# A decoder layer on eight cores: where the expert tiles of a mixture of experts get their routing weights

## The chip, the cores and the metric

The kernel runs on all 8 NeuronCores of one Trainium2 chip. Each core takes two of the sixteen batches (2 x 128 rows of 256 numbers) through the whole layer, and no core talks to another. The metric is the time of the slowest core in microseconds, the median of several runs; a smaller one is better.

A core has five engines with a queue each: PE (TensorE, matrix products), DVE (VectorE), ACT (ScalarE), POOL (GpSimd) and SP (SyncE, which here issues most of the DMA transfers). They meet at semaphores alone. PSUM, where PE writes, has eight banks of 512 floats per partition.

## The reference

```python
x = _layernorm(x + attn(x))
x = _layernorm(x + xattn(x, ctx_2048))
x = _layernorm(x + ffn(x))
...
def _moe(x2d, Wg, Wu, Wd, cw):
    g = jnp.einsum('th,ehi->eti', x2d, Wg)
    u = jnp.einsum('th,ehi->eti', x2d, Wu)
    a = jax.nn.silu(g) * u * cw.T[:, :, None]
    return jnp.einsum('eti,eih->th', a, Wd)
...
cw_large = jnp.zeros((T, NUM_EXPERTS), x.dtype).at[rows, sel].add(w)
cw_small = jnp.zeros((T, NUM_CHUNK), x.dtype).at[rows, sel // GROUP].add(w)
large = _moe(x, Wg, Wu, Wd, cw_large)
small = _moe(x, cWg, cWu, cWd, cw_small)
return (large + SMALL_SCALE * small).reshape(B, S, H)
```

The change lies in the last part, `ffn`. A router gives each row of x four of 32 experts and a weight for each. Every expert is computed for every row, and its hidden values are multiplied by the row's weight for that expert (`cw`, zero for most). There are 32 experts with 96 hidden units, and 16 smaller "chunks" with 128, whose weight is the sum over two experts times 0.05.

## The kernel before

The program runs three stages in order: attention (A), cross attention (L and B), and the experts (C, `stage_c`). In C the hidden units of all experts lie behind each other and are cut into 40 tiles of 128: tiles 0 to 23 hold the experts (a tile of 128 crosses from one expert of 96 units to the next), 24 to 39 hold one chunk each. The hidden units stand on the partitions, the core's 256 rows of x on the free axis.

The products are kept near full float32: each operand is split in a high part that PE takes exactly and a low part that holds the rest, and three products (high by high, high by low, low by high) stand for one. So for a tile t

- SP loads its weights (`e_raw`, 384 KB) eight tiles ahead; a buffer is free once its tile is split;
- ACT makes the high part (L1315), POOL the low part (L1299, from tile 3), three tiles ahead of PE;
- PE does `up(t)`, 12 products for the gate and the up half (L1505 to L1507);
- ACT takes silu of the gate half (L1342), DVE multiplies it by the up half: `gate(t)`, L1396;
- PE does `weights(t)`, one product (L1514) of a selection table `sel` with the routing weights `cwT`, which puts into PSUM (`bank_c`), on each of the 128 partitions, the weight row of the expert to which that partition belongs; `sel` is loaded once, 20 KB per partition, in stage B;
- DVE multiplies the two: `hidden(t)`, L1447; ACT takes the high part (L1353), DVE the low part (L1449);
- PE does `down(t)`, six products (L1522 to L1524), which add up over all tiles.

The order of each engine's instructions is written out by hand. Each of 42 steps does `up(t)`, the hidden product of a tile one to three behind, and `down` of the tile before that; up to step 12 `up` and `gate` stand ahead of the hidden work (`early`), from step 13 on behind it, and the distance is then one tile:

```python
behind = 3 if t < 8 else 2 if t < 12 else 1
...
early = [t < 13 for t in range(STEPS)]
hidden_in = [range(hidden_after(t - 1), hidden_after(t)) for t in range(STEPS)]
summed_in = [range(0)] + hidden_in[:-1]
```

`weights(t)` waits for `hidden(t - 1)`, since both use one half of `bank_c`.

Of the kernel before, what the change touches and what calls it, by code (L numbers as in the profile page):

```python
# [20 lines left out]
P = 128  # L21
# [1194 lines left out]
GATED = 4  # L1216


def late_buffers(sb):
# [3 lines left out]
    e.sel = sb("sel", [P, TILES * P], F32R)  # L1223
# [11 lines left out]
def stage_c(nc, a, sem, sb, banks, xres, stats, ident, norm, e, a_done, B):  # L1235
# [15 lines left out]
    w_first = sem("e_w_first")  # L1251
    w_high, w_ready, tile_done, sum_ready = sem("e_w_high"), sem("e_w_ready"), sem("e_tile_done"), sem("e_sum_ready")
# [137 lines left out]
    def vector(dve):  # L1390
        link = chains["dve"].link

        def gate(t):
            dve.wait_ge(silu_ready, t + 1)
            dve.wait_ge(u_ready, t + 1)
            dve.tensor_tensor(gated[t % GATED][:], sg[t % 2][:], bank_u[t % 2][:, 0:NT], ALU.mult).then_inc(gated_ready, 1)  # L1396

# [38 lines left out]

        for b in range(1, NB):
# [48 lines left out]
    def tensor(pe):  # L1486
# [78 lines left out]
def layout(inputs):  # L1565
# [50 lines left out]
    sel = np.zeros((TILES, 2, 2, NE, P), f)  # L1616
    for t in range(TILES):
        for i in range(P):
            if t < E_TILES:
                sel[t, 0, :, (t * P + i) // EH, i] = 1  # L1620
            else:
                c = ((t - E_TILES) * P + i) // CH
                sel[t, 1, :, c * NE // NCH:(c + 1) * NE // NCH, i] = 1
    out["sel"] = sel.reshape(TILES, P, P).transpose(1, 0, 2).reshape(P, TILES * P)
# [16 lines left out]
```

## Time and profile before

| | |
|---|---|
| median of three runs | 293.15 us (292.78 to 293.24) |
| the profiled execution, its own time | 292.65 us |
| its span, first to last instruction, slowest core | 290.8 us |
| spans of the eight cores | 289.0 to 290.8 us |
| PE busy | 239.9 us (82%) |
| DVE, ACT, POOL busy | 190.7, 189.8, 164.0 us |
| chain of work that ended last, PE's share | 51% |

The experts' products begin at 188.1 us and end at 285.6 us. What the profile calls busy on PE counts overlapping products; how far apart two products start says what each holds PE's queue for. The 1.85 us between the span and the execution's own time lie outside of the traced instructions. Times in the rows are microseconds from the start of the span unless they are in ns; core 2 is the slowest core.

### The profile page before, as it was taken

Reading aid. Unit: us, or ns where it says so; the run is one execution under the profiler, and the core shown is the slowest. Engines: PE = TensorE matmul, PEld = TensorE weight load, DVE = VectorE, ACT = ScalarE, POOL = GpSimd, SP = SyncE. Lnnn points to the kernel's source line nnn. Section 1 sums busy time; section 2 is a strip of 40 time slices with the busy share of each in tenths; the row PEclk is TensorE's granted clock in tenths of the full one; section 3 lists DMA queues with packets and bytes.
Section 4 is the critical chain, followed back from the end, with each engine's and each line's share of the span. In section 5 each row is a group of like instructions: output and inputs, shape, how many; then the busy total and the mean of one; then the engine's idle time right before and its main releaser. Section 6 shows DMA issues by size and latency. Waiting matters only on the chain.

```text
span 290.8 us, 4948 instructions; the slowest of 8 cores (289.0 to 290.8 us)
## 1 busy us (share of the span) xinstructions
PE 239.9 (82%) x1560; PEld 204.7 (70%) x1560; DVE 190.7 (66%) x565; ACT 189.8 (65%) x535; POOL 164.0 (56%) x199
## 2 busy tenths in 40 slices
PE   3779986394788998999999566599898999999991
PEld 1356653173577777878787443498898999999991
DVE  1668776987655677787877687575545555555554
ACT  1289983436789989989889852076564665566620
POOL 3195004257355795786767321159864988888722
PEclk9989999668699999999999985569999999999998
DMA  4534800228960609324002101317735476551001
GB/s 107 126 143 112 181 0 0 72 108 215 264 217 0 219 0 349 125 106 75 0 0 43 31 1 55 110 51 179 199 117 164 123 200 169 173 167 42 0 2 36
DMA packets 11147, 31.13 MB, mean 107 GB/s; under 512 B 2545, under 2 KB 4338, under 8 KB 10482
## 3 DMA queue, kind: packets, MB, share of 16 engines
q1 hardware_dynamic: 9280, 19.53, 23.5%
q0 software_dynamic: 1296, 11.01, 13.5%
q10 hardware_dynamic: 546, 0.27, 0.3%
q8 instruction: 13, 0.21, 0.3%
q14 instruction: 12, 0.10, 0.1%
HBM read 32.65 MB, written 0.26 MB: 113 GB/s over the span
## 4 chain that ended last, share of the span: by engine, by line
PE 51%; ACT 19%; DVE 17%; POOL 6%; issue 4%; DMA 1%; POOLq 0%; ACTq 0%; DVEq 0%
PE bank L1505 7%; PE bank L1506 7%; PE bank L1507 7%; ACT sb_probs L266 4%; PE bank L1146 3%; ACT sb_normed L901 3%; PE bank L1522 3%; PE bank L1524 3%; PE bank L1523 3%; PE bank L1084 3%; ACT sb_b_probs L929 2%; PE bank L1085 2%; PE bank L1514 2%; PE bank L1156 2%; ACT sb_normed L907 2%
## 5 line engine op out<-in xcount | busy, mean ns | idle before, releaser
L1299 POOL TENSOR_TENSOR sb_e_wl<-sb_e_raw,sb_e_wh 128x768 fp32r<-128x768 f32 x37 | 69.0, 1872 | 24.4 <-ACT sb_e_wh L1315 24.4
L1505 PE MATMUL bank<-sb_x_h,sb_e_wh 128*128 128x256 f32 x160 | 46.0, 288 | 0.0
L1506 PE MATMUL bank<-sb_x_h,sb_e_wl 128*128 128x256 f32 x160 | 45.8, 286 | 0.0
L1507 PE MATMUL bank<-sb_x_l,sb_e_wh 128*128 128x256 f32 x160 | 45.7, 286 | 0.0
L1353 ACT ACTIVATE sb_e_hid_h<-bank 128x256 fp32r<-128x256 f32 x40 | 15.4, 385 | 33.3 <-DVE bank L1447 31.1
L1315 ACT ACTIVATE sb_e_wh<-sb_e_raw 128x768 fp32r<-128x768 f32 x40 | 33.7, 844 | 0.0
L1505 PEld LDWEIGHTS bank<-sb_x_h,sb_e_wh 128*128 128x128 f32 x160 | 31.3, 196 | 0.0
L1506 PEld LDWEIGHTS bank<-sb_x_h,sb_e_wl 128*128 128x128 f32 x160 | 31.2, 195 | 0.0
L1507 PEld LDWEIGHTS bank<-sb_x_l,sb_e_wh 128*128 128x128 f32 x160 | 31.2, 195 | 0.0
L851 POOL TENSOR_TENSOR sb_b_probs<-sb_b_probs,sb_b_precip 128x256 f32<-128x256 f32 x32 | 19.8, 639 | 19.3 <-DVE sb_b_precip L992 19.3
L1449 DVE TENSOR_TENSOR sb_e_hid_l<-bank,sb_e_hid_h 128x256 fp32r<-128x256 f32 x40 | 17.0, 425 | 19.5 <-ACT sb_e_hid_h L1353 19.5
L1084 PE MATMUL bank<-sb_w,sb_xq_h 128*128 128x512 f32 (+1 forms) x64 | 24.9, 401 | 5.4 <-DVE sb_xq_l L759 5.4
L969 DVE BATCH_NORM_STATS2 sb_b_st<-bank 128x6 f32<-128x128 f32 x96 | 22.0, 285 | 10.8 <-PE bank L1085 7.5
L165 POOL TENSOR_SCALAR sb_ln_veps<-sb_ln_mv 128x1 f32<-128x1 f32 x8 | 3.1, 384 | 44.7 <-DVE sb_ln_mv L170 44.6
L929 ACT ACTIVATE sb_b_probs<-bank,sb_b_negmax 128x128 f32<-128x128 f32 x64 | 23.0, 393 | 8.0 <-DVE sb_b_negmax L987 8.0
L901 ACT ACTIVATE sb_normed<-bank,sb_b_nbias,sb_b_nrstd 128x128 f32<-128x128 f32 x64 | 24.2, 476 | 4.3 <-POOL sb_b_nbias L844 4.3
L1447 DVE TENSOR_TENSOR bank<-sb_e_gated,bank 128x256 f32<-128x256 f32 x40 | 17.1, 428 | 11.5 <-PE bank L1514 11.5
L843 POOL TENSOR_TENSOR sb_b_nrstd<-sb_b_nvar,sb_b_minus_half 128x6 f32<-128x6 f32 x16 | 22.9, 1430 | 1.3
L1522 PE MATMUL bank<-sb_e_wh,sb_e_hid_h 128*128 128x256 f32 x80 | 22.8, 285 | 0.8 <-DVE sb_e_hid_l L1449 0.8
L1396 DVE TENSOR_TENSOR sb_e_gated<-sb_e_sg,bank 128x256 f32<-128x256 f32 x40 | 16.9, 422 | 9.5 <-PE bank L1507 6.8
L1146 PE MATMUL bank<-sb_b_pT,sb_vv 128*128 128x256 f32 x64 | 18.3, 411 | 5.6 <-ACT sb_b_pT L935 5.5
L1085 PE MATMUL bank<-sb_w,sb_xq_l 128*128 128x512 f32 (+1 forms) x64 | 22.7, 372 | 0.0
(196 smaller groups left out, 674.5 us busy)
## 6 DMA issues: line engine op xcount, KB each, us to landing
sb_e_raw<-w_tiles SPq DMA_DIRECT2D x40, 384.0 KB, 3.5
sb_w<-w_pairs POOLq DMA_DIRECT2D x4, 1536.0 KB, 8.8
sb_sel<-sel POOLq DMA_DIRECT2D x1, 2560.0 KB, 11.3
sb_wc_raw<-wc_pairs SPq DMA_DIRECT2D x4, 512.0 KB, 5.3
sb_wp<-wproj_pairs POOLq DMA_DIRECT2D x4, 512.0 KB, 8.8
sb_xT<-xT SPq DMA_DIRECT2D x1, 256.0 KB, 4.1
sb_w_o<-w_oT SPq DMA_DIRECT2D x1, 256.0 KB, 3.1
sb_xres<-x SPq DMA_DIRECT2D x1, 256.0 KB, 4.7
```

Source lines behind the costliest of these rows:

```text
L843: link(pool.tensor_tensor(nrstd[:, s], nvar[:, s], e.minus_half[:], ALU.pow))
L901: ins = act.activation(normed[:, s, i, :], bank_q[s][:, i * XD:(i + 1) * XD], ACT.Identity, bias=nbias[:, s, i:i + 1], scale=nrstd[:, s, i ...
L929: ins = act.activation(probs[:, s, i, :], bank_s[s][:, i * P:(i + 1) * P], ACT.Exp, bias=negmax[:, s, i:i + 1], accum_out=psum_[:, s, i:i ...
L1084: pe.matmul(out, e.x_h[:, b, kind, c, :], w8[gp % 2][:, c, cols], start=(c == 0), stop=False)
L1085: mm = pe.matmul(out, e.x_l[:, b, kind, c, :], w8[gp % 2][:, c, cols], start=False, stop=(c == KC - 1))
L1146: mm = pe.matmul(bank_s[s][:, g * XH * P:(g + 1) * XH * P], vv[h % 3][:, g, :], pT[:, s, g * XH:(g + 1) * XH, :].rearrange("p h t -> p (h ...
L1299: pool.tensor_tensor(w_l[k][:], e.raw[t % RAWS][:], w_h[k][:].bitcast(F32), ALU.subtract).then_inc(w_ready, 1)
L1315: act.activation(w_h[k][:], e.raw[t % RAWS][:], ACT.Copy).then_inc(w_high, 1)
L1505: pe.matmul(bank[:, 0:NT], w_h[k][:, col], e.x_h[:, c, :], start=(c == 0), stop=False)
L1506: pe.matmul(bank[:, 0:NT], w_l[k][:, col], e.x_h[:, c, :], start=False, stop=False)
L1507: mm = pe.matmul(bank[:, 0:NT], w_h[k][:, col], e.x_l[:, c, :], start=False, stop=(c == KC - 1))
L1522: pe.matmul(out, hid_h[p][:, own(b)], wd_h, start=(t == 0), stop=False)
```

## The change

From tile 13 on (`DIRECT`) the selection product is gone. The routing weights are brought into a table `cw_full` with 48 columns (32 experts, and 16 chunks already summed and scaled: `whole_rows`, three DVE instructions after the first hidden product). In front of the selection product of tile 4 (`ROWS_AT`) PE transposes it, DVE copies the 48 rows of 256 to SBUF, and SP writes them to a small DRAM tensor. From there SP loads, for each tile from 13 on, the row of its expert onto the partitions that belong to it, one row of 1 KB to 32, 64, 96 or 128 partitions, into one of six buffers `cw_spread` (`SPREAD`). A tile of the experts takes two such transfers, a chunk's one. The hidden product reads that buffer, and the gate product of these tiles writes to the two halves of `bank_c`, which are free by then. The selection table has 13 tiles.

```diff
+DIRECT, SPREAD, ROWS_AT = 13, 6, 4
...
+    def spread(sp, d):
+        if d == DIRECT:
+            sp.wait_ge(rows_kept, 1)
+            sp.dma_start(rows_dram, e.cw_rows[:]).then_inc(rows_stored, 16)
+            sp.wait_ge(rows_stored, 16)
+        if d >= DIRECT + SPREAD:
+            sp.wait_ge(hid_ready, d - SPREAD + 1)
+        for lo, hi, row in runs(d):
+            sp.dma_start(e.cw_spread[d % SPREAD][lo:hi, :], rows_dram[row:row + 1, :].to_broadcast([hi - lo, NT])).then_inc(cw_loaded[d % SPREAD], 16)
+
...
             sp.dma_start(e.raw[t % RAWS][:], a["w_tiles"][t]).then_inc(w_loaded[t % RAWS], 16)
+            if t - RAWS >= DIRECT:
+                spread(sp, t - RAWS)
+        for d in range(TILES - RAWS, TILES):
+            spread(sp, d)
...
+        def gated_at(t):
+            return gated[t % GATED][:] if t < DIRECT else bank_c[:, part(t)]
...
+        def whole_rows():
+
+            pairs = e.cw_full[:, :, 0:NE].rearrange("p b (c two) -> p b c two", two=2)
+            small = e.cw_full[:, :, NE:NE + NCH]
+            link(dve.tensor_copy(e.cw_full[:, :, 0:NE], route_psum["prob"]))
+            dve.tensor_tensor(small, pairs[:, :, :, 0], pairs[:, :, :, 1], ALU.add).then_inc(rows_summed, 1)
+            dve.wait_ge(rows_summed, 1)
+            dve.tensor_scalar(small, small, CHUNK_SCALE, None, ALU.mult).then_inc(rows_ready, 1)
...
-            dve.wait_ge(c_ready, d + 1)
-            dve.tensor_tensor(bank_hid[:, part(d)], gated[d % GATED][:], bank_c[:, 0:NT], ALU.mult).then_inc(hid_ready, 1)
+            if d < DIRECT:
+                dve.wait_ge(c_ready, d + 1)
+                weight = bank_c[:, 0:NT]
+            else:
+                dve.wait_ge(cw_loaded[d % SPREAD], spreads(d))
+                weight = e.cw_spread[d % SPREAD][:]
+            if d == ROWS_AT:
+                dve.wait_ge(rows_turned, 1)
+                dve.tensor_copy(e.cw_rows[:], bank_c[0:NE + NCH, NT:2 * NT]).then_inc(rows_kept, 1)
+            dve.tensor_tensor(bank_hid[:, part(d)], gated_at(d), weight, ALU.mult).then_inc(hid_ready, 1)
...
+            if t == ROWS_AT:
+                pe.wait_ge(rows_ready, 1)
+                for b in range(NB):
+                    mm = pe.transpose(bank_c[0:NE + NCH, NT + b * T:NT + (b + 1) * T], e.cw_full[:, b, :], ident[:])
+                mm.then_inc(rows_turned, 1)
...
-                weights(d)
+                if d < DIRECT:
+                    weights(d)
```

SP's queue shows the new transfers. Before, from the load of tile 11 on, there are only the weight loads, each behind the low part of the tile eight before it:

```order
L1273 DMA sb_e_raw<-w_tiles 128x768 [waits e_w_ready] x29
L1276 DMA out<-sb_xres 128x256 [waits n_normed] x2
```

Now the same place holds the copy to DRAM and the spreads; the first rows here begin with the loads of tiles 11 to 21, and behind them stand the spreads of tiles 13 to 15 (each in two pieces of a tile's partitions):

```order
L1300 DMA sb_e_raw<-w_tiles 128x768 [waits e_w_ready] x11
L1287 DMA cw_rows_dram<-sb_cw_rows 48x256 [waits cw_rows_kept]
L1292 DMA sb_cw_spread<-cw_rows_dram 64x256 [waits cw_rows_stored]
L1292 DMA sb_cw_spread<-cw_rows_dram 64x256
L1300 DMA sb_e_raw<-w_tiles 128x768 [waits e_w_ready]
L1292 DMA sb_cw_spread<-cw_rows_dram 32x256
L1292 DMA sb_cw_spread<-cw_rows_dram 96x256
L1300 DMA sb_e_raw<-w_tiles 128x768 [waits e_w_ready]
L1292 DMA sb_cw_spread<-cw_rows_dram 96x256
L1292 DMA sb_cw_spread<-cw_rows_dram 32x256
```

The load of tile 22 now stands behind the landing of the copy and the issues of the first spread, and every later load up to that of tile 39 behind a spread.

DVE's queue at the change from tile 12 to tile 13 reads before (a hidden product, its low part, the gate product of the next tile; `bank3` is `bank_c`, `bank2` holds the hidden values):

```order
L1447 TENSOR_TENSOR bank2<-sb_e_gated0,bank3 128x256 [waits c_ready,gated_ready]
L1449 TENSOR_TENSOR sb_e_hid_l0<-bank2,sb_e_hid_h0 128x256 [waits h_high]
L1396 TENSOR_TENSOR sb_e_gated1<-sb_e_sg1,bank7 128x256 [waits u_ready,silu_ready]
L1447 TENSOR_TENSOR bank2<-sb_e_gated1,bank3 128x256 [waits c_ready,gated_ready]
L1449 TENSOR_TENSOR sb_e_hid_l1<-bank2,sb_e_hid_h1 128x256 [waits h_high]
```

and now:

```order
L1498 TENSOR_TENSOR bank2<-sb_e_gated0,bank3 128x256 [waits c_ready,gated_ready]
L1500 TENSOR_TENSOR sb_e_hid_l0<-bank2,sb_e_hid_h0 128x256 [waits h_high]
L1430 TENSOR_TENSOR bank3<-sb_e_sg1,bank7 128x256 [waits u_ready,silu_ready]
L1498 TENSOR_TENSOR bank2<-bank3,sb_cw_spread1 128x256 [waits cw_loaded1,gated_ready]
L1500 TENSOR_TENSOR sb_e_hid_l1<-bank2,sb_e_hid_h1 128x256 [waits h_high]
```

The order is the same; the hidden product of tile 13 waits for a transfer where it waited for a product, and the two operands have changed their places.

PE's queue from the end of one `down` to the next `up` holds, before, in each of the steps from 14 on:

```order
L1523 MATMUL bank<-sb_e_wl,sb_e_hid_h 128x256
L1524 MATMUL bank<-sb_e_wh,sb_e_hid_l 128x256
L1514 MATMUL bank<-sb_cwT,sb_sel 128x256 [waits hid_ready]
L1505 MATMUL bank<-sb_x_h,sb_e_wh 128x256 [waits silu_ready,e_w_ready]
L1506 MATMUL bank<-sb_x_h,sb_e_wl 128x256
```

and now:

```order
L1581 MATMUL bank<-sb_e_wl,sb_e_hid_h 128x256
L1582 MATMUL bank<-sb_e_wh,sb_e_hid_l 128x256
L1558 MATMUL bank<-sb_x_h,sb_e_wh 128x256 [waits silu_ready,e_w_ready]
L1559 MATMUL bank<-sb_x_h,sb_e_wl 128x256
```

One product of 19 is gone, and with it PE's wait for the hidden product.

## Rows read from the trace of the kernel before

**Rows 1.** One stretch: busy us (count) of PE, PEld, DVE, ACT, POOL; clock, DMA share, GB/s

```profile
231.00:260.00 29.00, 29.00 (x247) 29.00 (x246) 16.35 (x39) 17.82 (x39) 24.36 (x13) 1.00 0.65 185
```

**Rows 2.** Timeline of PE: start, duration, line, out<-in, shape, count

```profile
273.81 0.28 PE L1514 MATMUL bank<-sb_cwT,sb_sel 128*128 128x256 f32 x1
...
276.07 0.28 PE L1514 MATMUL bank<-sb_cwT,sb_sel 128*128 128x256 f32 x1
```

**Rows 3.** Waits, 190 to 291 us: who <- whom: total us, times, longest

```profile
DVE bank L1447 <- PE bank L1514: 11.5, 27, 0.7
```

**Rows 4.** Timeline at the end, tile 39; in brackets idle time ahead and releaser

```profile
282.37 0.42 DVE L1396 TENSOR_TENSOR sb_e_gated<-sb_e_sg,bank 128x256 f32<-128x256 f32 x1
...
283.21 0.43 DVE L1447 TENSOR_TENSOR bank<-sb_e_gated,bank 128x256 f32<-128x256 f32 x1 [0.42 <-PE bank L1514]
...
284.57 0.39 PE L1522 MATMUL bank<-sb_e_wh,sb_e_hid_h 128*128 128x256 f32 x1 [0.76 <-DVE sb_e_hid_l L1449]
```

**Rows 5.** Timeline of the first steps: a small DVE operation, transposes, gate products

```profile
194.38 0.23 DVE L1431 CAST sb_cw_stack<-bank 128x64 fp32r<-128x64 f32 x1
...
196.26 0.38 PE L1490 MATMUL bank<-sb_ident,sb_cw_stack 128*128 128x128 f32 x2
...
201.54 0.42 DVE L1396 TENSOR_TENSOR sb_e_gated<-sb_e_sg,bank 128x256 f32<-128x256 f32 x1 [0.85 <-PE bank L1507]
...
206.02 0.42 DVE L1396 TENSOR_TENSOR sb_e_gated<-sb_e_sg,bank 128x256 f32<-128x256 f32 x1 [0.60 <-PE bank L1507]
206.36 0.42 DVE L1447 TENSOR_TENSOR bank<-sb_e_gated,bank 128x256 f32<-128x256 f32 x1
```

**Rows 6.** SP's issues; then issues by line: count, KB, us to landing

```profile
5.90 0.38 SPq L233 DMA_DIRECT2D sb_w_o<-w_oT  x1
6.32 0.47 SPq L234 DMA_DIRECT2D sb_b_o<-b_o  x1
...
sb_w_o<-w_oT SPq DMA_DIRECT2D x1, 256.0 KB, 3.1
...
sb_b_o<-b_o SPq DMA_DIRECT2D x1, 128.0 KB, 4.3
```

**Rows 7.** The same two transfers on core 0, by line

```profile
L233 SPq DMA_DIRECT2D sb_w_o<-w_oT x1: 378/378/378, 5.9 to 5.9; - x1
...
DMA to landing us min/median/max: 3.6/3.6/3.6
...
L234 SPq DMA_DIRECT2D sb_b_o<-b_o x1: 468/468/468, 6.4 to 6.4; - x1
...
DMA to landing us min/median/max: 5.8/5.8/5.8
```

**Rows 8.** Weight loads issued from 72.9 to 75.9 us: count, first and last issue, landing

```profile
L1273 SPq DMA_DIRECT2D sb_e_raw<-w_tiles x5: 487/707/913, 72.7 to 75.7; - x5
...
DMA to landing us min/median/max: 9.4/9.8/10.3
```

**Rows 9.** Loads of tiles 21 to 23; hidden products of tiles 13 and 31

```profile
216.97 4.79 SPq L1273 DMA_DIRECT2D sb_e_raw<-w_tiles  x3
...
224.99 0.43 DVE L1447 TENSOR_TENSOR bank<-sb_e_gated,bank 128x256 f32<-128x256 f32 x1
...
265.19 0.43 DVE L1447 TENSOR_TENSOR bank<-sb_e_gated,bank 128x256 f32<-128x256 f32 x1 [0.42 <-PE bank L1514]
```

**Rows 10.** Timeline of the engines behind the hidden product of tile 16

```profile
231.39 0.43 DVE L1447 TENSOR_TENSOR bank<-sb_e_gated,bank 128x256 f32<-128x256 f32 x1 [0.42 <-PE bank L1514]
...
231.85 0.39 ACT L1353 ACTIVATE sb_e_hid_h<-bank 128x256 fp32r<-128x256 f32 x1 [0.86 <-DVE bank L1447]
...
232.27 0.42 DVE L1449 TENSOR_TENSOR sb_e_hid_l<-bank,sb_e_hid_h 128x256 fp32r<-128x256 f32 x1 [0.45 <-ACT sb_e_hid_h L1353]
...
233.32 1.87 POOL L1299 TENSOR_TENSOR sb_e_wl<-sb_e_raw,sb_e_wh 128x768 fp32r<-128x768 f32 x1 [0.38 <-ACT sb_e_wh L1315]
...
234.79 0.29 PE L1522 MATMUL bank<-sb_e_wh,sb_e_hid_h 128*128 128x256 f32 x1
```

More of the change, by code:

```diff
@@ L1222, in late_buffers @@
     e.raw = [sb(f"e_raw{i}", [P, WTILE], F32) for i in range(RAWS)]
-    e.sel = sb("sel", [P, TILES * P], F32R)
+    e.sel = sb("sel", [P, DIRECT * P], F32R)
+    e.cw_full, e.cw_rows = sb("cw_full", [P, NB, NE + NCH], F32), sb("cw_rows", [NE + NCH, NT], F32)
+    e.cw_spread = [sb(f"cw_spread{i}", [P, NT], F32) for i in range(SPREAD)]
     e.gate, e.gate_h, e.gate_l = sb("gate", [P, KC, NE], F32), sb("gate_h", [P, KC, NE], F32R), sb("gate_l", [P, KC, NE], F32R)
@@ L1251, in stage_c @@
     w_first = sem("e_w_first")
+    rows_summed, rows_ready, rows_turned, rows_kept, rows_stored = (sem("cw_rows_" + n) for n in ("summed", "ready", "turned", "kept", "stored"))
+    rows_dram = nc.dram_tensor("cw_rows_dram", (NE + NCH, NT), F32, kind="Internal").ap()
+    cw_loaded = [sem(f"cw_loaded{i}") for i in range(SPREAD)]
     w_high, w_ready, tile_done, sum_ready = sem("e_w_high"), sem("e_w_ready"), sem("e_tile_done"), sem("e_sum_ready")
@@ L1265, in w_split, with runs, spreads @@
             eng.wait_ge(w_ready, t - AHEAD + 1)
+    def runs(d):
+        if d >= E_TILES:
+            return [(0, P, NE + (d - E_TILES) * P // CH)]
+        edges = sorted({0, P} | {x - d * P for x in range(0, E_TILES * P, EH) if 0 < x - d * P < P})
+        return [(lo, hi, (d * P + lo) // EH) for lo, hi in zip(edges, edges[1:])]
+    def spreads(d):
+        return 16 * sum(len(runs(x)) for x in range(DIRECT, d + 1) if x % SPREAD == d % SPREAD)
+    def spread(sp, d):
[7 more added lines that the diff above has]
+            sp.dma_start(e.cw_spread[d % SPREAD][lo:hi, :], rows_dram[row:row + 1, :].to_broadcast([hi - lo, NT])).then_inc(cw_loaded[d % SPREAD], 16)
     def sync(sp):
@@ L1395, in gate @@
             dve.wait_ge(u_ready, t + 1)
-            dve.tensor_tensor(gated[t % GATED][:], sg[t % 2][:], bank_u[t % 2][:, 0:NT], ALU.mult).then_inc(gated_ready, 1)
+            dve.tensor_tensor(gated_at(t), sg[t % 2][:], bank_u[t % 2][:, 0:NT], ALU.mult).then_inc(gated_ready, 1)
         def route():
@@ L1455, in vector @@
                 hidden(d)
+                if d == 0:
+                    whole_rows()
             if not early[t] and t < TILES:
@@ L1614, in layout @@
     out["gmask"] = (rows[:, None] == np.arange(HALF)[None]).astype(f)
-    sel = np.zeros((TILES, 2, 2, NE, P), f)
-    for t in range(TILES):
+    sel = np.zeros((DIRECT, 2, 2, NE, P), f)
+    for t in range(DIRECT):
         for i in range(P):
[L1619 to L1624, printed above, removed]
+            sel[t, 0, :, (t * P + i) // EH, i] = 1
+    out["sel"] = sel.reshape(DIRECT, P, P).transpose(1, 0, 2).reshape(P, DIRECT * P)
     return {n: np.ascontiguousarray(v) for n, v in out.items()}
```

## The prediction

> **What bounds the kernel now.** I read the table by stretches first. Between 231 and 260 us, in the run of tiles that the change touches, TensorE is busy for all of 29.00 us at a granted clock of 1.00 (2.4 GHz), while DVE has 16.35 and ACT 17.82 us of work, GpSimd 24.36, and the DMA engines a share of 0.65 [rows 1]. So here the end is set by what PE has to issue. The timeline of PE shows one step: from the selection product at 273.81 to the next at 276.07 us are 2.26 us for 19 products, 0.119 us each [rows 2] (2.2535 us per step from the hidden product of tile 16 to that of tile 31 [rows 9, 10], (265.19 - 231.39) / 15). (A product's row is 0.28 us long, but rows overlap; the spacing counts.) The waits say what it also does: DVE's hidden product idled 11.5 us in 27 places for it, with DVE otherwise unneeded [rows 3]. PE waits little in this stretch, so a product taken from PE is time gained, as long as nothing else becomes later than PE.
>
> **What is taken from PE.** 27 selection products (tiles 13 to 39) go. 26 of them lie ahead of the last gate product, on PE's full queue: 26 x 0.119 = 3.09 us. The last counts otherwise: at the end the hidden product of tile 39 starts at 283.21 although its gate product began at 282.37; on DVE a hidden product that waits for nothing starts 0.34 us after its gate product, as at 206.02 and 206.36 [rows 5], so it could start at 282.71, 0.50 us sooner, and the down products behind it, for which PE idled 0.76 us, move up by that 0.50 [rows 4]. Together 3.59 us.
>
> **What is added to PE and DVE.** Two transposes in step 7, ahead of the selection product of tile 4. The nearest row is the pair of 128x128 transposes, 0.38 us from first start to last end where one is 0.27 long, so 0.11 apart [rows 5]: 0.22, taken as 0.24 us, in a full queue; bounds 0 (if PE would have waited anyway in step 8) and 0.4. On DVE three small operations on 64 columns or fewer follow the first tile: by the nearest row 0.23 us each [rows 5], some 0.8 us with their waits. The gate product two steps on had 0.85 us of idle ahead of it [rows 5], which covers them; I take 0, and 0.2 as the upper bound. One more copy of 48x256, 0.42 us like the hidden product, falls in step 7 after the gate product, whose idle time of 0.60 us [rows 5] comes back in the step behind and covers it: 0. The gate and hidden products change where operands lie (gate now writes PSUM, hidden reads the weights from SBUF), each still with one operand in SBUF and one in PSUM: 0. The selection table shrinks from 2560 to 832 KB, but nothing waited for it: 0. So without the transfers the change is worth -3.59 + 0.24 = -3.35 us.
>
> **What the transfers cost.** Each of 27 tiles now needs 128 KB spread from one or two rows of 1 KB in DRAM to 128 partitions. It is issued on SP right behind the weight load of eight tiles later, and both use the same rings, in order. On SP two waits are new: for the copy to land, with the load of tile 22 behind it, and for the hidden product six tiles back, which is long done. A load has five tiles, some 11 us, until its split, and absorbs the first. Nobody else waits for the loads; but DVE waits for the spread, ACT's split into high part waits for DVE, and ACT's silu and weight split stand behind that in its queue.
> The kernel has one transfer of just this form: the bias b_o, one row of 1 KB to 128 partitions. It was issued at 6.32 and took 4.3 us to land, at 10.6; the transfer ahead of it in the queue, twice its size and no broadcast, was issued at 5.90 and took 3.1, landing at 9.0 [rows 6]. So the broadcast held the rings for 1.6 us longer. On core 0 the same pair is 6.4 + 5.8 = 12.2 and 5.9 + 3.6 = 9.5: 2.7 us [rows 7]. What a plain transfer holds the rings for is shown by five weight loads that stood in a queue: issued from 72.7 to 75.7 us, they landed 9.4 to 10.3 us later, so at 82.1 to 86.0, four in 3.9 us, 1.0 us for 384 KB [rows 8]; a plain 128 KB would then be a third, 0.33 us. With idle rings a load costs more: 0.65 x 2.2535 = 1.46 us per tile [rows 1]. The spread is therefore bounded by 0.33 us (reading one row 128 times costs what any read costs) and 2.7 us (core 0). I take 1.6, since b_o is the same operation; it ran among other loads at the start, but here too a load goes ahead of it.
> The Trainium skill, "DMA: Bandwidth & Descriptors", Anatomy of one DMA, puts the moving part of a transfer at its bytes by 436 GB/s. By that, as an estimate, the spread would be 0.30 us and the sum -3.35 us; the row of b_o does not agree.
>
> **The sum.** A tile with load and spread holds the rings for 1.0 + 1.6 = 2.6 us, when they are backed up; PE without its selection product wants one each 2.2535 - 0.119 = 2.13 us. That goes for tiles 13 to 31; from 32 on there are no loads, and 1.6 us fits. First spread: SP reaches it when the weights of tile 13 are split, at 216.97 [rows 9]; the copy of 48 KB to DRAM goes behind a load that took about 3 us and must land, so 220.5; two issues of 0.33 us, then 2.0 us that a transfer takes beyond its 1.0 us of data (3.0 less 1.0) and 1.6: 224.7, with the 0.24 us of the transposes 224.9. The hidden product of tile 13 stood at 224.99 [rows 9]: in time, just. From there the spreads come each 2.6 us: that of tile 31 at 224.9 + 18 x 2.6 = 271.7, where the hidden product stood at 265.19 [rows 9], 6.5 us before. Part of this is slack: from the hidden product at 231.39, over ACT and the low part that ends at 232.69, to its down product at 234.79 are 2.1 us that nothing filled [rows 10]. So PE is 4.4 us late at tile 31. The last eight steps and the end give back 8 x 0.119 + 0.50 = 1.45. Net +2.95 us, against the profiled execution's 292.65 us: 295.6. That execution is 0.5 us below the median of 293.15, so I forecast **296.1 us**. Its own range: 0.1 us in the price of a spread moves the sum by 18 x 0.1 = 1.8 us, so 1.45 to 2.0 us give 293.4 to 303.
>
> **Rivals.**
> *In time, faster.* The spreads cost the rings 1.1 us or less: eleven tiles read two different rows, half of the partitions each, and b_o was one row, read by all 16 engines while every core started up. Then 1.0 + 1.1 stays under 2.13, no spread is late, and the 3.35 us are gained: 289.8 us. It decides at about 1.45 us per spread, where lateness (18 x 0.32 = 5.8 less 2.1 of slack) and gain meet. For it: GB/s in the stretch are 185 [rows 1], and SP and the rings have gaps; against it: b_o.
> *The round trip sets the pace.* Even with free rings, a spread of tile 20 is issued only after the hidden product of tile 16: from its start at 231.39 over ACT at 231.85, the silu and the split of tile 20 behind it, to GpSimd's low part of tile 20 from 233.32 to 235.19 [rows 10] are 3.80 us, then 0.7 us of issues on SP and 3.6 to 4.3 us to land: 8.1 to 8.8 us for four tiles, 2.03 to 2.20 each, where PE needs 2.13. At the upper end each of the 19 steps gains 0.05 instead of 0.119 us, 1.3 us less in all: -2.05, 291.1 us; at 4.5 us to land the 19 steps gain nothing, 2.26 us less in all: 292.1 us.
> *The row is hot.* If 128 reads of one row pile up at one place in memory as on core 0, 2.7 us a spread, the rings need 3.7 us: 18 x 1.1 = 19.8 us more than the forecast, 316 us, since the slowest core counts. Against it: the profiled core shows 1.6, and eleven of the tiles read two rows, each by half as many engines' reads.
> The Trainium skill, "SBUF — State Buffer", A bandwidth-pool intuition that's wrong, puts a single port of HBM at about 22.5 GB/s; a row behind one port would, as an estimate, take 5.8 us per spread. The 1.6 us of b_o speak against one port.
>
> **How the numbers follow.** Forecast (rings full, 1.45 to 2.0 us a spread) 0.42, of which 0.04 fall within 0.2% of the time before; in time 0.33; round trip 0.11, of which 0.05 faster, 0.04 the same and 0.02 slower; hot row 0.14. So faster 0.38, the same 0.08, slower 0.54, with 0.2% (0.6 us) about what a measurement of this kernel can tell from no change. The range starts below the case in time, 289.2, and goes into the hot row up to 308, which leaves out about 0.1 above and 0.08 below. As both signs hold much chance: the forecast alone is 293.4 to 303.
>
> **What would show it.** Right: the hidden product idles for a DMA, from tile 15 or so on in nearly every step up to 31; PE waits for the low part or for weights; landing of a spread grows from tile to tile; the step in 235 to 265 us is over 2.26 us, and near 2.13 from tile 33 on. Wrong: steps of 2.13 from tile 14 on, DVE's hidden product right behind gate, spreads landing in under 4.5 us. The transposes show in step 7 as 0.2 us of PE; the end shows in an idle time of PE near 0.26 instead of 0.76 us. If PE's clock fell below 1.00 in the stretch, for the waits, the forecast would be too low.

## The result, and the profile after

The changed kernel takes 300.04 us (297.58 to 303.54, four runs) where the kernel before takes 292.96: a ratio of 1.0215, with an interval of 1.0138 to 1.0292. So it is slower, by 1.4 to 2.9%, some 6 us; the forecast was 296.1, in a range of 289.2 to 308.0. The profiled execution is the fastest of the four: 297.58 us, span 295.8, on core 1. The ratio leaves out the fourth run, 303.54 us, in which one die was granted a lower clock (the other three have a mean of 299.2 us); where that befell an experiment further down, the spans of the other die are compared, and the text says so.

The page after, its groups by line and its DMA issues (line, operation, count | busy us, mean ns | idle time ahead and what ended it; then KB each and median us to landing):

```profile
L1330 POOL TENSOR_TENSOR sb_e_wl<-sb_e_raw,sb_e_wh 128x768 fp32r<-128x768 f32 x37 | 68.4, 1867 | 31.3 <-ACT sb_e_wh L1346 31.2
...
L1498 DVE TENSOR_TENSOR bank<-bank,sb_cw_spread 128x256 f32<-128x256 f32 x27 | 11.7, 433 | 17.8 <-DMA sb_cw_spread<-cw_rows_dram 17.3
...
sb_e_raw<-w_tiles SPq DMA_DIRECT2D x40, 384.0 KB, 5.1
...
sb_cw_spread<-cw_rows_dram SPq DMA_DIRECT2D x16, 128.0 KB, 5.9
```

The hidden product idled 11.5 us for PE in [rows 3]; now it idles 17.3 us for the spreads, in 13 of 27 tiles. PE's stretch table of the same kernel, in the columns of [rows 1]:

```profile
231.00:260.00 29.00, 23.99 (x190) 23.01 (x189) 13.57 (x35) 15.76 (x35) 20.16 (x12) 0.97 0.82 203
...
273.00:286.00 13.00, 13.00 (x115) 13.00 (x114) 8.38 (x21) 8.73 (x19) 10.99 (x7) 1.00 0.18 50
```

Between 231 and 260 us PE now stands idle for 5.0 of 29 us; in [rows 1] it was busy for all of them. Behind 273 us, when the last spreads are in time, it is full again.

PE's granted clock fell too, as the forecast had allowed for. On core 1 it was 0.50 (the level of 1.2 GHz) from 258 to 261 us, and PE had idled 1.88 us shortly before (PE's stretch table, then its timeline):

```profile
258.00:261.00 3.00, 3.00 (x17) 3.00 (x16) 1.97 (x6) 2.13 (x5) 2.80 (x2) 0.50 0.50 142
```

```profile
256.57 0.39 PE L1580 MATMUL bank<-sb_e_wh,sb_e_hid_h 128*128 128x256 f32 x1 [1.88 <-DVE sb_e_hid_l L1500]
...
268.09 0.39 PE L1580 MATMUL bank<-sb_e_wh,sb_e_hid_h 128*128 128x256 f32 x1 [1.31 <-DVE sb_e_hid_l L1500]
```

That is not what sets the time: at 268.09 PE still waits 1.31 us for the low part of tile 28, whose spread was late, and cores 0 and 4, whose clock stayed at 1.00 from 195 to 290 us, have spans of 295.4 us for core 1's 295.8.

The timeline of the engines shows one turn of what it waits for, from the hidden product of tile 20 to that of tile 24:

```profile
244.25 0.43 DVE L1498 TENSOR_TENSOR bank<-bank,sb_cw_spread 128x256 f32<-128x256 f32 x1 [3.08 <-DMA sb_cw_spread<-cw_rows_dram]
...
245.26 0.85 ACT L1346 ACTIVATE sb_e_wh<-sb_e_raw 128x768 fp32r<-128x768 f32 x1
...
246.19 1.87 POOL L1330 TENSOR_TENSOR sb_e_wl<-sb_e_raw,sb_e_wh 128x768 fp32r<-128x768 f32 x1 [2.86 <-ACT sb_e_wh L1346]
...
248.08 0.35 SPq L1300 DMA_DIRECT2D sb_e_raw<-w_tiles  x1
...
248.86 0.34 SPq L1292 DMA_DIRECT2D sb_cw_spread<-cw_rows_dram  x1
...
255.21 0.43 DVE L1498 TENSOR_TENSOR bank<-bank,sb_cw_spread 128x256 f32<-128x256 f32 x1 [3.04 <-DMA sb_cw_spread<-cw_rows_dram]
```

The hidden product of tile 20 releases ACT, which splits tile 24 behind it; GpSimd's low part of tile 24 ends at 248.06; only then SP issues the load of tile 32 and, behind it, the spread of tile 24; it takes 6.25 us to land, and at 255.21 the hidden product of tile 24 starts, 10.96 us after that of tile 20. The next turn, to tile 28 at 266.73, is 11.52. PE without its selection product needs 4 x 2.08 = 8.3 us for four tiles. So a spread that is late makes the one four tiles on late: the long waits stand at tiles 20, 24 and 28 (3.08, 3.04 and 3.58 us).

Where the time went, on the slowest core of each kernel: up to the hidden product of tile 13 the changed kernel loses 0.94 us (225.93 against 224.99 [rows 9]), from there to tile 31 6.46 us (46.66 against 40.20), and from there to the end it gains 2.46 (23.19 against 25.65). The sum is 4.94 us, and the two profiled executions differ by 4.93.

Early on, another part of the change costs time on some cores. Core 4, around the three small DVE operations (timelines of DVE and GpSimd):

```profile
190.94 9.13 POOL L1330 TENSOR_TENSOR sb_e_wl<-sb_e_raw,sb_e_wh 128x768 fp32r<-128x768 f32 x5 [7.54 <-ACT sb_e_wh L1346]
```

```profile
197.36 2.76 DVE L1476 TENSOR_TENSOR sb_cw_full<-sb_cw_full 128x32 f32<-128x32 f32 x1
200.15 0.18 DVE L1478 TENSOR_SCALAR sb_cw_full<-sb_cw_full 128x32 f32<-128x32 f32 x1
200.25 0.41 DVE L1430 TENSOR_TENSOR sb_e_gated<-sb_e_sg,bank 128x256 f32<-128x256 f32 x1
```

An add of 128x32, both operands in SBUF, takes 2.76 us there and ends 0.05 us after GpSimd's row of subtractions (190.94 + 9.13 = 200.07). On core 2 it takes 2.86 us, on core 1, where a subtraction ended soon after its start, 0.41. The gate product of tile 4 stands behind it. Core 1 loses nothing by it.

### The profile page after: what moved, and what is told of

Read it like the earlier page. It is cut to its first block, busy times and chain, and to the rows that moved or that the text cites. A ratio compares the mean times of both kernels' runs of the same rounds, so it can differ in the third digit from the quotient of the medians.

```text
span 295.8 us, 4942 instructions; the slowest of 8 cores (291.8 to 295.8 us)
## 1 busy us (share of the span) xinstructions
PE 238.5 (81%) x1535; PEld 201.4 (68%) x1535; DVE 190.4 (64%) x569; ACT 189.8 (64%) x535; POOL 162.9 (55%) x199
## 4 chain that ended last, share of the span: by engine, by line
PE 31%; ACT 20%; DVE 17%; POOL 15%; issue 9%; DMA 6%; POOLq 0%; ACTq 0%; SPq 0%; DVEq 0%
POOL sb_e_wl L1330 9%; DMA sb_cw_spread<-cw_rows_dram 5%; ACT sb_probs L266 4%; PE bank L1146 3%; ACT sb_normed L901 3%; PE bank L1558 3%; PE bank L1560 3%; PE bank L1559 3%; PE bank L1084 3%; ACT sb_b_probs L929 2%; PE bank L1085 2%; ACT sb_pT_h L273 2%; PE bank L1156 2%; ACT sb_normed L907 2%; POOL sb_b_nrstd L843 1%
## 5 line engine op out<-in xcount | busy, mean ns | idle before, releaser
L1558 PEld LDWEIGHTS bank<-sb_x_h,sb_e_wh 128*128 128x128 f32 x160 | 31.9, 199 | 0.0
L1559 PEld LDWEIGHTS bank<-sb_x_h,sb_e_wl 128*128 128x128 f32 x160 | 31.8, 199 | 0.0
L1580 PE MATMUL bank<-sb_e_wh,sb_e_hid_h 128*128 128x256 f32 x80 | 23.8, 298 | 7.0 <-DVE sb_e_hid_l L1500 6.9
L1498 DVE TENSOR_TENSOR bank<-bank,sb_cw_spread 128x256 f32<-128x256 f32 x27 | 11.7, 433 | 17.8 <-DMA sb_cw_spread<-cw_rows_dram 17.3
L1582 PE MATMUL bank<-sb_e_wh,sb_e_hid_l 128*128 128x256 f32 x80 | 22.8, 285 | 0.0
L1581 PE MATMUL bank<-sb_e_wl,sb_e_hid_h 128*128 128x256 f32 x80 | 22.7, 284 | 0.0
```

What stands on the lines that cost most here:

```text
L1558: pe.matmul(bank[:, 0:NT], w_h[k][:, col], e.x_h[:, c, :], start=(c == 0), stop=False)
L1559: pe.matmul(bank[:, 0:NT], w_l[k][:, col], e.x_h[:, c, :], start=False, stop=False)
L1580: pe.matmul(out, hid_h[p][:, own(b)], wd_h, start=(t == 0), stop=False)
L1582: mm = pe.matmul(out, hid_l[p][:, own(b)], wd_h, start=False, stop=(t == TILES - 1))
```

## The experiments

Three theories of the waits. **A**, the forecast's: the rings (the DMA queues that loads and spreads share) are full, since a spread holds them for 1.6 us. **B**: the rings have room, but the issue of a spread hangs on the split of its own tile, and so on the hidden product four tiles back; the round trip sets the pace. **C**: the one row that 128 reads go to is hot. The medians, against the kernel before on the same chip (292.9 to 293.3 us):

| run | us | ratio, interval |
|---|---|---|
| lead6 | 294.76 | none: lower clock on one die |
| lead4 | 293.97 | none: lower clock on one die |
| no_spreads | 293.09 | 0.9986, 0.9962 to 1.0011 |
| plain_rows | 297.10 | 1.0137, 1.0113 to 1.0162 |
| psum_add | 299.07 | 1.0208, 1.0168 to 1.0249 |
| lead4_psum | 290.14 | 0.9898, 0.9868 to 0.9928 |
| lead4_psum_19 | 292.22 | 0.9981, 0.9966 to 0.9997 |
| spread_first | 295.69 | 1.0072, 1.0040 to 1.0104 |
| lead4_psum2 | 291.54 | none: lower clock on one die |
| lead4_twice | 293.70 | 0.9984, 0.9961 to 1.0008 |
| before_sel13 | 293.16 | 1.0004, 0.9988 to 1.0019 |
| chunks_only | 289.83 | 0.9881, 0.9860 to 0.9902 |

**Issuing the spreads earlier: lead6 and lead4.** The edit (lead4 has `SPREAD` 8 and `LEAD` 4, lead6 6 and 6):

```diff
-            if t - RAWS >= DIRECT:
-                spread(sp, t - RAWS)
-        for d in range(TILES - RAWS, TILES):
+            if t - LEAD >= DIRECT:
+                spread(sp, t - LEAD)
+        for d in range(TILES - LEAD, TILES):
```

> Each spread is issued on SP behind the load six tiles on, not eight, with the same six buffers: some 4.3 us (two steps) earlier, and no longer behind the low part of its own tile. Traffic is unchanged. Theory A (rings full, 1.6 us a spread, as forecast): the head start takes 4.3 us of the lateness and no more, landings grow from tile to tile, so about 296 us. Theory B (round trip: hidden product of a tile, split of the tile four on, issue of that tile's spread, landing, hidden product four on; the rings have room): the loop is opened, no spread is late, 288 to 290 us, and landings stay at 4 to 6 us throughout.

> As lead6, but behind the load four tiles on and with eight buffers: 8.5 us earlier than in the changed kernel. A: the landing takes longer with each tile (2.6 us of ring time against 2.13 us of PE), over 10 us by tile 31, and about 292 us. B: the same time as lead6, 288 to 290 us, landings flat at 4 to 6 us.

The waits are gone: in lead4 no hidden product of any core idles for a spread, and in lead6 one does on core 2 (0.8 us) and one on core 3 (0.2 us). The landings did not get shorter. Transfers of lead4, core 0, by line (count, duration of the issue, first and last issue; us to landing), once from 222 to 270 us, and those of the changed kernel from 222 to 280 us behind them:

```profile
L1292 SPq DMA_DIRECT2D sb_cw_spread<-cw_rows_dram x26: 320/432/1943, 223.0 to 263.4; - x26
...
DMA to landing us min/median/max: 3.1/6.9/9.0
```

```profile
L1292 SPq DMA_DIRECT2D sb_cw_spread<-cw_rows_dram x37: 319/428/930, 221.7 to 276.4; - x37
...
  DVE bank L1498: 17.3, 13
...
DMA to landing us min/median/max: 3.1/5.4/7.9
```

A spread takes 6.9 us to land in lead4 (5.5 on core 3 of lead6) and 5.4 in the changed kernel, and yet only the changed kernel waits for it. So a landing of that length does no harm when the spread is issued early enough; what is too long in the changed kernel is the way to the issue and the landing together, and theory B has its first support. B missed the landings of lead4 (4 to 6 us were expected). It also missed the time, since the stretches of two cores of lead4 differ (columns as in [rows 1], core 0 first, core 4 then):

```profile
240.00:260.00 20.00, 20.00 (x175) 20.00 (x174) 12.32 (x29) 14.29 (x30) 18.05 (x10) 1.00 0.96 249
```

```profile
240.00:260.00 20.00, 20.00 (x152) 20.00 (x151) 10.70 (x25) 12.46 (x27) 15.72 (x9) 0.81 0.95 247
```

Both PEs are busy throughout, but core 4's granted clock is 0.81, between the two levels, where core 0's 1.00 is the full 2.4 GHz; core 4 does 152 products for 175, a step in 2.40 us for 2.08. The spans of the die with the full clock have a median of 286.6 us in lead4, where the kernel before has 290.2 on that die: 3.6 us less. lead6 has 286.3 there, in the three of four runs in which that die kept its clock. Two steps of head start thus do all that four do.

**The change without its transfers: no_spreads.**

```diff
-            if t - RAWS >= DIRECT:
+            if t - RAWS == DIRECT:
                 spread(sp, t - RAWS)
-        for d in range(TILES - RAWS, TILES):
-            spread(sp, d)
...
-                dve.wait_ge(cw_loaded[d % SPREAD], spreads(d))
-                weight = e.cw_spread[d % SPREAD][:]
+                dve.wait_ge(cw_loaded[DIRECT % SPREAD], spreads(DIRECT))
+                weight = e.cw_spread[DIRECT % SPREAD][:]
```

> Only the spread of tile 13 is loaded, and all hidden products from tile 13 on read that one buffer: the weights of tiles 14 to 39 are left out, all else of the change stays. Both theories: the sum without transfers, -3.35 us, 289.8 us; if a removed product is worth the 0.17 us by which the last steps of the changed kernel are shorter (2.08 for 2.25), 288.4. A time over 291 would mean that the change costs something beside the transfers.

The time, 293.09 us, is that of the kernel before: a miss for both theories. The cores in the profile (span, mean clock):

```profile
die 0 (median of its cores): 286.5 us, clock 0.926
die 1 (median of its cores): 289.3 us, clock 0.922
```

Over the runs, die 0 has a median of 286.6 us, 3.6 less than the kernel before there, close to the 3.35 of the sum, though by two errors of the sum that cancel (below). Die 1 loses it: on its core 4 the clock is 0.81 from 235 to 249 us, and again from 257 to 265. On core 7, the slowest, the single spread also came 1.7 us late and the small add waited. So where the clock is full the time comes out at the sum without transfers, and as the lower clock comes with a single spread in the rings, it does not need the others.

**One row or 128 rows: plain_rows.**

```diff
-            sp.dma_start(e.cw_spread[d % SPREAD][lo:hi, :], rows_dram[row:row + 1, :].to_broadcast([hi - lo, NT])).then_inc(cw_loaded[d % SPREAD], 16)
+            sp.dma_start(e.cw_spread[d % SPREAD][lo:hi, :], a["w_tiles"][d][lo:hi, 0:NT]).then_inc(cw_loaded[d % SPREAD], 16)
```

> The spreads read 128 different rows of 1 KB, from the expert weights, in place of one row 128 times; the routing weights from tile 13 on are left out, and place, size and number of transfers stay. Theory C (the one row is hot): the pile-up is gone, at most 293 us. A and B: as the changed kernel, 297 to 303 us.

297.1 us, the lower end of A and B, and 4 us above what C allows. The hidden products still wait, 11.6 us in 12 places on core 4 (rows by line, 222 to 280 us: who waited; us to landing):

```profile
  DVE bank L1498: 11.6, 12
...
DMA to landing us min/median/max: 2.0/3.9/6.1
```

C falls as the main cause. The landings are shorter than the 5.4 of the changed kernel, but on this core PE had a clock of 0.81 from 230 us on, and the loads came further apart (its hidden values are no longer mostly zero; whether that lowers the clock is not shown); whether the single row costs something is not settled by it.

**The load behind the spread: spread_first.**

```diff
-            sp.dma_start(e.raw[t % RAWS][:], a["w_tiles"][t]).then_inc(w_loaded[t % RAWS], 16)
             if t - RAWS >= DIRECT:
                 spread(sp, t - RAWS)
+            sp.dma_start(e.raw[t % RAWS][:], a["w_tiles"][t]).then_inc(w_loaded[t % RAWS], 16)
```

> In the changed kernel's place on SP, each spread is issued ahead of the weight load, not behind it. Theory B (round trip): the landing is shorter by the data of one load, 1.0 to 1.5 us, and with it the loop over four tiles, so some 4 us of the lateness go: 294 to 297 us. Theory A (rings full): the same bytes in the same rings, 299 to 301.

295.69 us, as B has it, with the same bytes in the same rings. The waits of core 7 from 222 to 285 us (who <- whom: us, times, longest):

```profile
DVE bank L1498 <- DMA sb_cw_spread<-cw_rows_dram: 12.7, 14, 2.3
```

From tile 20 to tile 24 the turn is now 244.42 to 252.60, 8.2 us (3.8 to the issue, 3.9 to landing, and the spread is in time), for 10.96 above. Shortening the loop by a part gives back a part; opening it (lead6) gives back all.

**The price of a spread in the rings: lead4_twice.** It builds on lead4_psum2, below.

```diff
+        if d >= E_TILES:
+            n, k = d - E_TILES, d % SPREAD
+            if n >= SPREAD:
+                sp.wait_ge(again_loaded[k], 16)
+            sp.dma_start(e.cw_again[k][:], rows_dram[row:row + 1, :].to_broadcast([P, NT])).then_inc(again_loaded[k], 16)
...
```

> lead4_psum2 with each of the 16 chunk spreads issued a second time, into buffers that nobody reads. It measures the price of a spread in the rings, by how much later the last spread and the loads land. Price 1.6 us (the forecast): 16 x 1.6 = 25.6 us more of ring time from 236 us on, where the rings have some 10 us to spare before the end: loads and spreads late, 300 us or more. Price 0.6 us (by the packets' time in the changed kernel): 9.6 us, the last spread lands at 275 and not 266 us, still ahead of its use, 288 to 290.5.

The last spread (that of tile 39) on core 0, in lead4_psum2 and in lead4_twice (its issue; us to landing):

```profile
L1292 SPq DMA_DIRECT2D sb_cw_spread<-cw_rows_dram x1: 319/319/319, 260.8 to 260.8; - x1
...
DMA to landing us min/median/max: 4.7/4.7/4.7
```

```profile
L1294 SPq DMA_DIRECT2D sb_cw_spread<-cw_rows_dram x1: 451/451/451, 268.8 to 268.8; - x1
...
DMA to landing us min/median/max: 5.5/5.5/5.5
```

It lands at 274.3 and not at 265.5 us; 15 added spreads stand ahead of it, so one costs some 8.8 / 15 = 0.59 us beside the loads, an estimate, since the rings of lead4_psum2 may have had room for part of them. A bound needs no second kernel: in lead4_twice ten tiles, of a load and two spreads each, lie between the landings of two loads on core 0 (235.78 + 10.0 = 245.8 and 263.51 + 5.9 = 269.4 us, issue and time to landing), 2.36 us for each tile; with 1.0 us for the load [rows 8] that leaves at most 0.68 for a spread. In lead4_psum2 the last spreads, with no load between them, land 0.34 us apart (264.07, 264.40, 264.75, 265.09 and 265.43): there a spread costs what any 128 KB cost by [rows 8], 0.33. The price of 0.6 is met, that of 1.6 us refuted. The time, 293.7, is above the 288 to 290.5 expected: with two spreads a tile the rings want 1.0 us [rows 8] to 1.46 (0.65 of 2.25 [rows 1]) for the load and 1.2 for the spreads, over PE's 2.08, and on five of the eight cores spreads from tiles 26 to 29 on are late again (8.1 us of waits on core 1, 9.4 on core 7). That is theory A's mechanism, at twice the traffic.

**The small operations: psum_add, lead4_psum and lead4_psum2.** First the add takes one operand from PSUM (psum_add, and with lead4 lead4_psum); then the sum stays in PSUM, and the scaling reads it there (lead4_psum2, on top of lead4; its edit of these operations is shown):

```diff
-            dve.tensor_tensor(small, pairs[:, :, :, 0], pairs[:, :, :, 1], ALU.add).then_inc(rows_summed, 1)
+            first = route_psum["prob"].rearrange("p b (c two) -> p b c two", two=2)[:, :, :, 0]
+            both = route_psum["key"][:, :, 0:NCH]
+            dve.tensor_tensor(both, first, pairs[:, :, :, 1], ALU.add).then_inc(rows_summed, 1)
             dve.wait_ge(rows_summed, 1)
-            dve.tensor_scalar(small, small, CHUNK_SCALE, None, ALU.mult).then_inc(rows_ready, 1)
+            dve.tensor_scalar(small, both, CHUNK_SCALE, None, ALU.mult).then_inc(rows_ready, 1)
+            dve.wait_ge(rows_ready, 1)
```

> One operand of the small add behind the first hidden product is read from PSUM (the probabilities still stand there) and not from SBUF. In the changed kernel this add of 128x32 took 2.86 us on some cores, until a GpSimd subtraction ended. Theory P (DVE, with both operands in SBUF, waits for GpSimd's subtraction): the add takes about 0.2 us, the gate product of tile 4 comes up to 2 us sooner, and the time is 298 us, or nearer to 300 where the later waits for spreads take it up. If the add is slow for another reason, nothing changes: 300.

> lead4 and psum_add together. Theory B with P: no wait for a spread and no slow add; on a die whose clock stays at 1.00 the spans are 2 us under those of lead4 (286.5), 284 to 285. Theory T (with PE dense, one die is granted a clock of 0.81 from about 236 us on, steps 2.40 instead of 2.08 us): that die ends at 289 to 290, the time is 291 to 292.5. If both dies keep 1.00: 287 to 288.

> lead4_psum with the small scaling taken from PSUM too (the sum is left in PSUM, in a part that the router no longer uses). In lead4_psum the add took 0.19 us on all cores, but on some the scaling behind it, from SBUF to SBUF, took 2.62 us, again until GpSimd's subtractions ended. Theory P: both are short now on every core, the two steps from the gate product of tile 2 to that of tile 4 take 4.4 us everywhere (not 6.2), and the slowest core gains up to 1.8 us: 288 to 289 us where both dies keep a clock of 1.00. If another SBUF operation behind them waits instead: 290.

In psum_add and lead4_psum the add takes 0.19 us on every core, but the wait moves on to the scaling. DVE's timeline in lead4_psum, core 0, where GpSimd's subtractions end at 200.74:

```profile
197.94 0.19 DVE L1477 TENSOR_TENSOR sb_cw_full<-bank,sb_cw_full 128x32 f32<-128x32 f32 x1
198.16 2.62 DVE L1479 TENSOR_SCALAR sb_cw_full<-sb_cw_full 128x32 f32<-128x32 f32 x1
200.70 0.41 DVE L1430 TENSOR_TENSOR sb_e_gated<-sb_e_sg,bank 128x256 f32<-128x256 f32 x1
```

And in lead4_psum2, core 0:

```profile
197.77 0.20 DVE L1478 TENSOR_TENSOR bank<-bank,sb_cw_full 128x32 f32<-128x32 f32 x1
198.00 0.19 DVE L1480 TENSOR_SCALAR sb_cw_full<-bank 128x32 f32<-128x32 f32 x1
198.22 0.42 DVE L1430 TENSOR_TENSOR sb_e_gated<-sb_e_sg,bank 128x256 f32<-128x256 f32 x1
```

With PSUM on one side of each, both are short on all eight cores. Theory P holds; it had to cover the scaling too. In psum_add nothing is gained that can be measured (1.0208 for 1.0215); on its cores 1, 5, 6 and 7 the scaling took 2.2 to 2.6 us in place of the add, and spreads are waited for as before (17.2 us on core 6), so what the short add alone is worth stays open. lead4_psum, with both dies at 1.00 in three of its four runs, is 3 us faster than the kernel before; theory T's time for it (291 to 292.5) missed. lead4_psum2 was measured on a chip on which cores of one die had the lower clock in every run (2 and 3 in the profile); its other die has a median of 284.9 us, 5 less than the kernel before there.

**What a product is worth: lead4_psum_19 and before_sel13.** The first adds a product per step to lead4_psum, the second shrinks the table of the kernel before:

```diff
                 if d < DIRECT:
                     weights(d)
+                else:
+                    pe.matmul(bank_out[0][:, D:D + NT], e.sel[:, d % DIRECT * P:(d % DIRECT + 1) * P], e.cwT[:], start=False, stop=False)
```

```diff
-    e.sel = sb("sel", [P, TILES * P], F32R)
+    e.sel = sb("sel", [P, 13 * P], F32R)
...
-            pe.matmul(bank_c[:, 0:NT], e.sel[:, t * P:(t + 1) * P], e.cwT[:], start=True, stop=True).then_inc(c_ready, 1)
+            pe.matmul(bank_c[:, 0:NT], e.sel[:, t % 13 * P:(t % 13 + 1) * P], e.cwT[:], start=True, stop=True).then_inc(c_ready, 1)
...
```

> lead4_psum with one product more per step from tile 13 on, of the form and at the place of the removed selection product, into a part of PSUM that nobody reads: PE has 19 products again. Theory T (the lower clock comes from PE's denser work): no die falls to 0.81, steps of 2.20 to 2.25 us, 291 to 293 us. If the transfers bring the lower clock: a die at 0.81 and 19 x 0.133 = 2.53 us per step, 297 to 299. It also tells what one product is worth: lead4_psum's steps at a clock of 1.00 against these.

> The kernel before with a selection table of 13 tiles, used in turn (the weights of tiles 13 to 39 are then the wrong ones): the number of products, their form and order stay, and the buffers that lie behind the table in SBUF move. In the kernel before a product takes 0.1186 us of PE's queue from the first expert step on, in the changed kernel and lead4_psum_19 0.1155. Theory S (where the buffers lie sets this): steps of 2.20 us as in lead4_psum_19, 291 to 292 us. Theory G (gate products written to PSUM and weights read from SBUF set it): 2.25 us steps, 293.

DVE's hidden products of tiles 16 and 31, core 0, in lead4, lead4_psum_19 and before_sel13:

```profile
231.62 0.43 DVE L1498 TENSOR_TENSOR bank<-bank,sb_cw_spread 128x256 f32<-128x256 f32 x1
...
262.82 0.43 DVE L1498 TENSOR_TENSOR bank<-bank,sb_cw_spread 128x256 f32<-128x256 f32 x1
```

```profile
232.22 0.43 DVE L1499 TENSOR_TENSOR bank<-bank,sb_cw_spread 128x256 f32<-128x256 f32 x1
...
265.12 0.43 DVE L1499 TENSOR_TENSOR bank<-bank,sb_cw_spread 128x256 f32<-128x256 f32 x1
```

```profile
231.90 0.43 DVE L1447 TENSOR_TENSOR bank<-sb_e_gated,bank 128x256 f32<-128x256 f32 x1 [0.42 <-PE bank L1514]
...
265.70 0.43 DVE L1447 TENSOR_TENSOR bank<-sb_e_gated,bank 128x256 f32<-128x256 f32 x1 [0.42 <-PE bank L1514]
```

Fifteen steps take 31.20, 32.90 and 33.80 us, so 2.080, 2.193 and 2.253 each. The product itself is worth 0.113 us, near the 0.119 of the forecast; another 0.060 us per step come with the changed kernel, where 19 products are spaced 0.1155 and not 0.1186. Where the table ends does not set that: before_sel13 has the old steps, so theory S fails for the one place tried; other places of the buffers were not tried.

**From tile 24 on only: chunks_only.** The edit, against lead4_psum2:

```diff
-DIRECT, SPREAD, ROWS_AT, LEAD = 13, 8, 4, 4
+DIRECT, SPREAD, ROWS_AT, LEAD = 24, 8, 4, 4
```

> lead4_psum2 with the change from tile 24 on only: the 11 expert tiles from 13 to 23 keep their selection product, and the 22 transfers that they took are gone; 16 chunk tiles get one spread each. By the steps of lead4_psum2 and the kernel before: 16 x (2.25 - 2.08) = 2.8 us and 0.4 at the end gained, 0.2 to 0.7 lost to the transposes and small operations, 290 to 291 us. Theory G (products are spaced 0.1155 and not 0.1186 us where gate writes PSUM and the weights are read from SBUF): steps of tiles 14 to 23 stay at 2.25 us, those from 25 on are 2.08. If something else of the changed kernel sets the spacing: 2.19 us for tiles 14 to 23 as well, and half a microsecond more gained.

289.83 us, 1.2% faster than the kernel before, on the chip on which lead4_psum2 had the lower clock; here all cores kept 1.00 from 225 to 280 us. DVE's hidden products of tiles 14, 22 and 23, core 6:

```profile
227.09 0.43 DVE L1501 TENSOR_TENSOR bank<-sb_e_gated,bank 128x256 f32<-128x256 f32 x1 [0.20 <-PE bank L1575]
```

```profile
244.64 0.43 DVE L1501 TENSOR_TENSOR bank<-sb_e_gated,bank 128x256 f32<-128x256 f32 x1 [0.40 <-PE bank L1575]
...
246.84 0.43 DVE L1501 TENSOR_TENSOR bank<-sb_e_gated,bank 128x256 f32<-128x256 f32 x1 [0.40 <-PE bank L1575]
```

Eight steps in 17.55 us are 2.19 each, with the old operands (gate in SBUF, weights in PSUM): theory G falls as well. What makes the products closer in every kernel derived from the changed one stays open.

## Why the prediction was right, and where it was wrong

**What bounds the kernel.** Right: with the waits gone PE is busy for all of 20 us at a clock of 1.00, and a product taken from it shortens the step.

**What is taken from PE.** 26 x 0.119 = 3.09 us: the product is right (0.113), the sum too small, since the step fell by 0.173 us (2.253 to 2.080), 4.5 us for 26. At the end the hidden product follows its gate product at once (its idle time fell from 0.42 to 0.03 us), and PE idles 0.52 us ahead of the last down products where 0.26 was expected: 0.24 of the 0.50 us came.

**What is added.** The transposes were 0.22 us for 0.24: from the gate product of tile 6 to that of tile 8 core 1 needs 4.63 us, where two steps behind are 2 x 2.207. The three small operations failed: "I take 0, and 0.2 as the upper bound" rested on 0.23 us each and on idle time that covers them. One of them waits for GpSimd, up to 2.86 us, and on cores 2, 4 and 7 the hidden product of tile 8 then stands some 2 us later behind the first one than on the others. The Trainium skill, "SBUF — State Buffer", SBUF: two separate sides, says that DVE and GpSimd share a pair of SBUF ports as an exclusive lock, for which a DVE operation contends in a two-port mode, or with two SBUF inputs when GpSimd's operation reads SBUF too. The trace agrees in this: where DVE's operation waited, it ended 0.03 to 0.05 us after one of GpSimd's, and reading from PSUM took the wait away. The scaling has only one SBUF input; in which mode it ran no run shows. On the slowest core it cost nothing.

**What the transfers cost.** Here the forecast failed: "I take 1.6, since b_o is the same operation". The gap between two landings was read as time in which the rings are held. lead4_twice gave some 0.59 us beside loads, 0.68 at most, and lead4_psum2 0.34 behind each other, near the lower bound of 0.33. The Trainium skill, "DMA: Bandwidth & Descriptors", Anatomy of one DMA, has bytes by 436 GB/s for the moving part, on the path of transfers that GpSimd issues; as an estimate that is 0.30 us for a spread. The text set it aside for b_o; the 0.34 of SP's spreads lies near it.

**The sum.** The first spread was well placed (the copy landed at 221.1 for 220.5, the spread at 225.8 for 224.9). "From there the spreads come each 2.6 us" is wrong as a cause: load and spread need at most about 2.0 us (0.96 of 2.08, by the DMA share of lead4), and a die with a full clock runs on at 2.08 us per step once the spreads are issued sooner. The lateness it gave, 4.4 us at tile 31 and 1.45 back at the end, is smaller than the 7.4 (0.94 + 6.46) and 2.5 of the trace, and those came by another mechanism. That the landing "grows from tile to tile" was half so: its median is 4.2 us for issues from 221 to 235, 6.2 up to 250, 6.5 up to 265 and 5.7 behind, so it grew and then stayed.

**The rivals.** "In time" had its condition met (under 1.1 us a spread) and did not come, so the condition was not enough: a cheap spread that is issued late is late. The round trip was the cause, and was priced at 8.1 to 8.8 us for four tiles, 291.1 to 292.1 us; the parts were 3.80 + 0.7 to the issue (measured 4.6) and "3.6 to 4.3 us to land" (measured 6.25, with two loads and other spreads in the rings). What made that landing so long stays open: the load ahead of it, issued at 248.08, landed after 2.9 us, and from 251 to 253 us the rings then moved 78 and 127 GB/s, for 203 over the stretch. At 11 us a turn the loop is slower than PE's 8.3, and once it is, lateness goes around in it. The hot row is excluded in size: some 0.59 us for 2.7.

**The time.** 300.0 us lies in the range and on the side forecast as likelier, at the upper end of the forecast's own 293.4 to 303, with the mechanism of a rival. That the sum came near is luck: a ring time taken nearly three times too long stood in for a round trip that was taken 2 to 3 us too short.

## What to carry to other kernels

Where a transfer takes the place of a computed operand, follow back what its *issue* waits for: if that hangs on the work that will wait for the transfer, time from one to the other, landing in a busy ring included, must fit into the distance in tiles; here, moving the issue two tiles forward took the waits away. A distance between two landings is not what a transfer costs the rings unless they are full of its like; issuing it twice and seeing how much later the last one lands comes nearer. And small DVE operations between SBUF tensors were not small beside a busy GpSimd here; with an operand in PSUM they were.

## What was not expected of the hardware

- A 128 KB broadcast of one 1 KB row costs 0.34 us between landings when only such transfers are left in the rings, and some 0.59 beside weight loads (an estimate from lead4_psum2 and lead4_twice).
- DVE's wait for GpSimd went past the end of one subtraction: on core 2 of the changed kernel the add started at 197.00, GpSimd's subtractions ended at 197.98 and 199.82, and the add at 199.86.
- The granted clock of some cores fell to 0.81, between the levels of 1.2 and 2.4 GHz. In lead4 and lead4_psum2 PE had run without a gap since 228 us or earlier when it fell, between 232 and 240 us. On one chip the cores of one die had the lower mean clock in all 21 runs of lead6, lead4 and no_spreads, and both dies in the four of plain_rows. On a second chip lead4_psum kept both dies at 1.00 in three of four runs, and lead4_psum_19 in all ten. On a third, cores of one die had it in the four runs of lead4_psum2, none in the four of chunks_only. That closer work of PE brings it would fit the chips one by one, but lead4_psum and lead4_psum_19, which differ in that alone, are not told apart by one run in four, and it stays open.
- Nineteen products of one form take 2.253 us in the kernel before and 2.193 in those derived from the changed one; neither the one smaller table that was tried nor the place of the two operands sets it.
